# Moving the x loads, x1 stores and first-block stores of a tile loop from SyncE's DMA queue to GpSimd's

### What does this kernel compute?

```python
# L0_attn_u: (1, 8192, 4096) float32
x = L0_attn_u
x = x + _layernorm(_L0_attn_ref(_layernorm(x), ...))   # S4 layer: a causal convolution of length 4096 along each row, plus D * u
x = x + _layernorm(_L0_ffn_ref(_layernorm(x), ...))    # 4096 x 4096 product, plus bias and two low-rank (LoRA) products

def _L0_attn_ref(u, ...):
    K = _s4_kernel(Lambda, p, q, B, Ct, step, L)
    y = irfft(rfft(u, n=2*L) * rfft(K, n=2*L), n=2*L)[..., :L]
    return y + D[0] * u

def _L0_ffn_ref(x, gate, kernel, bias, lora_A, lora_B, lora_A_shared, lora_B_shared):
    base_out = x @ kernel + bias
    # A_eff, B_eff: the low-rank factors chosen by gate
    return base_out + (x @ A_eff^T) @ B_eff^T + (x @ lora_A_shared^T) @ lora_B_shared^T
```

### What was edited?

SyncE keeps the load of tile 2 and the transposes of the loop. The other x loads, all x1 stores and all first-block stores become GpSimd's, in its program order: the store of tile 0 and the load of tile 3 ahead of the weight loads of the first block, the rest between the 32 weight loads of the first block and those of the second. The loads of tiles 3 to 7 signal new semaphores (`d_ug`), which VectorE waits on. The conditions that each transfer waits for are the same.

```diff
--- before.py
+++ after.py
@@ -198,6 +198,7 @@
         d_band, d_bias = sem("d_band"), sem("d_bias")
         d_la, d_lb, d_lsh = sem("d_la"), sem("d_lb"), sem("d_lsh")
         d_u = [sem(f"d_u{i}") for i in range(3)]
+        d_ug = [sem(f"d_ug{i}") for i in range(3)]
         d_x1out = [sem(f"d_x1out{i}") for i in range(3)]
         d_f0 = [sem("d_f00"), sem("d_f01")]
         d_w5, d_w6 = [sem(f"d_w5{i}") for i in range(4)], [sem(f"d_w6{i}") for i in range(4)]
@@ -323,25 +324,13 @@
             s.wait_ge(d_bias, 48)
             s.dma_start(out=bstk[96:98, :], in_=bias_scr).then_inc(d_bias, 16)
 
-            for i in range(TT + 3):
-                if i + 2 < TT:
-                    if i >= 1:
-                        s.wait_ge(d_x1out[(i - 1) % 3], 16 * ((i - 1) // 3 + 1))
-                        s.wait_ge(a_n2, i)
-                    s.dma_start(out=xb[(i + 2) % 3][:, :], in_=u[P * (i + 2):P * (i + 3), :]).then_inc(d_u[(i + 2) % 3], 16)
+            s.dma_start(out=xb[2][:, :], in_=u[2 * P:3 * P, :]).then_inc(d_u[2], 16)
+            for i in range(TT):
                 if i + 1 < TT:
                     if i == 3:
                         s.wait_ge(t_lb, 8)
                     transpose1(i + 1)
-                if i < TT:
-                    s.wait_ge(v_x1, 2 * (i + 1))
-                    s.dma_start(out=x1_scr[P * i:P * i + P, :], in_=xb[i % 3][:, :]).then_inc(d_x1out[i % 3], 16)
-                if i >= 3:
-                    t2 = i - 3
-                    s.wait_ge(v_f0, t2 + 1)
-                    s.dma_start(out=f_scr[P * t2:P * t2 + P, 0:512], in_=fst0[t2 % 2][:, :]).then_inc(d_f0[t2 % 2], 16)
-                if i < TT:
-                    transpose2(i)
+                transpose2(i)
 
             for oc in range(1, NF):
                 for t2 in range(TT):
@@ -395,9 +384,34 @@
             g.wait_ge(d_band, 16)
             for k in range(4):
                 g.dma_start(out=lbt[:, D * k:D * k + D], in_=lora_bt[P * k:P * k + P, :]).then_inc(d_lb, 16)
+
+            def load_u(t_i):
+                g.wait_ge(d_x1out[t_i % 3], 16 * ((t_i - 3) // 3 + 1))
+                g.wait_ge(a_n2, t_i - 2)
+                g.dma_start(out=xb[t_i % 3][:, :], in_=u[P * t_i:P * (t_i + 1), :]).then_inc(d_ug[t_i % 3], 16)
+
+            def store_x1(t_i):
+                g.wait_ge(v_x1, 2 * (t_i + 1))
+                g.dma_start(out=x1_scr[P * t_i:P * t_i + P, :], in_=xb[t_i % 3][:, :]).then_inc(d_x1out[t_i % 3], 16)
+
+            def store_f0(t2):
+                g.wait_ge(v_f0, t2 + 1)
+                g.dma_start(out=f_scr[P * t2:P * t2 + P, 0:512], in_=fst0[t2 % 2][:, :]).then_inc(d_f0[t2 % 2], 16)
+
+            store_x1(0)
+            load_u(3)
             n5 = 0
             for kg in range(6 * FC):
                 oc, f = kg // FC, kg % FC
+                if kg == FC:
+                    store_x1(1)
+                    for i in range(2, TT + 3):
+                        if i + 2 < TT:
+                            load_u(i + 2)
+                        if i < TT:
+                            store_x1(i)
+                        if i >= 3:
+                            store_f0(i - 3)
                 if oc == NF and f == 0:
                     for f6 in range(FC):
                         g.dma_start(out=w6[:, 512 * f6:512 * f6 + 512],
@@ -724,7 +738,10 @@
 
             def bn_piece(t_i, gg):
                 if gg == 0:
-                    v.wait_ge(d_u[t_i % 3], 16 * (t_i // 3 + 1))
+                    if t_i < 3:
+                        v.wait_ge(d_u[t_i], 16)
+                    else:
+                        v.wait_ge(d_ug[t_i % 3], 16 * (t_i // 3))
                     if t_i >= 2:
                         v.wait_ge(v_l1, L1 * (t_i - 2) + 1)
                 v.bn_stats(out=bnst[t_i % 2][:, 6 * gg:6 * gg + 6], in_=xb[t_i % 3][:, CH * gg:CH * gg + CH]).then_inc(v_bn, 1)
```

### What did one profiled run look like?

How to read it: one execution, slowest core, us unless ns; L and a number is a source line. 1 busy time by engine, 2 the same in 40 slices (tenths; PEclk the granted TensorE clock), 3 DMA queues, 4 the chain that set the end, 5 groups by cost and what they waited for, 6 DMA issues and landing times.

```text
span 736.6 us, 9845 instructions; the slowest of 8 cores (725.6 to 736.6 us)
## 1 busy us (share of the span) xinstructions
PE 607.0 (82%) x3255; PEld 315.5 (43%) x3255; DVE 252.7 (34%) x614; ACT 251.8 (34%) x461; POOL 141.9 (19%) x270
## 2 busy tenths in 40 slices
PE   0875135745797689999999999999999999999991
PEld 0863024514454345444444444444444444444440
DVE  4445717624866765100030030030030044443343
ACT  1032816654877786400030030030030033333333
POOL 0201000800000000086433434449420000000000
PEclk9987657876987898999999999999999999999997
DMA  6996999999899866689999879889999089999996
GB/s 187 192 165 119 184 253 264 168 189 327 218 267 270 261 118 186 200 131 140 162 209 165 102 167 143 102 154 165 156 192 273 15 203 313 294 293 297 291 287 232
DMA packets 125287, 148.37 MB, mean 201 GB/s; under 512 B 77651, under 2 KB 110868, under 8 KB 120084
## 3 DMA queue, kind: packets, MB, share of 16 engines
q1 hardware_dynamic: 83062, 105.27, 50.7%
q0 software_dynamic: 42176, 42.48, 42.1%
HBM read 129.23 MB, written 44.06 MB: 235 GB/s over the span
## 4 chain that ended last, share of the span: by engine, by line
PE 53%; DMA 20%; DVE 11%; ACT 7%; issue 4%; SPq 4%; DVEq 0%; ACTq 0%
PE pffn L585 26%; DMA fr<-f_scr 10%; PE pffn L611 5%; PE pconv L498 4%; DMA n2fm<-n1b 4%; PE pff L524 4%; PE pffn L592 4%; SPq L314 3%; DVE x1a L916 3%; ACT n1b L946 2%; DVE bnst L730 2%; DMA xb<-u 2%; DVE x1b L916 2%; PE pst L488 2%; DMA x1a<-x_scr 2%
## 5 line engine op out<-in xcount | busy, mean ns | idle before, releaser
L585 PE MATMUL pffn<-lbuf,n2fm 128*128 128x512 bf16 x896 | 194.0, 379 | 0.0
L410 POOL DMA_DIRECT2D lbuf<-wk x192 | 102.4, 617 | 350.6 <-PE pff L524 171.7
L585 PEld LDWEIGHTS pffn<-lbuf,n2fm 128*128 128x128 bf16 x896 | 87.7, 98 | 105.7
L611 PE MATMUL pffn<-w,n2fm 128*128 128x512 bf16 x512 | 113.1, 379 | 0.0
L885 DVE TENSOR_SCALAR_CACHE_REDUCE fst<-pffn 128x512 f32<-128x512 f32 x32 | 22.1, 692 | 205.7 <-PE pffn L596 205.7
L1017 ACT ACTIVATE fjunk<-fst 128x512 bf16<-128x512 f32 x32 | 20.1, 630 | 205.0 <-DVE fst L885 205.0
L611 PEld LDWEIGHTS pffn<-w,n2fm 128*128 128x128 bf16 x512 | 50.0, 98 | 60.5
L488 PE MATMUL pst<-n2fm,rb 128*128 128x128 bf16 x224 | 27.6, 260 | 54.0 <-DMA n2fm<-n1b 52.9
L821 DVE SCALAR_TENSOR_TENSOR ya<-xb,ds,pconv 128x512 f32<-128x512 f32 x64 | 47.8, 747 | 55.2 <-PE pconv L503 32.8
L524 PE MATMUL pff<-lbuf,n2fm 128*128 128x512 bf16 x256 | 56.5, 379 | 1.8 <-DVE fst L857 1.1
L498 PE MATMUL pconv<-tb,n2fm 128*128 128x512 bf16 (+3 forms) x256 | 57.2, 356 | 0.0
(11 more groups left out here) (176 smaller groups left out, 568.4 us busy)
## 6 DMA issues: line engine op xcount, KB each, us to landing
lbuf<-wk POOLq DMA_DIRECT2D x192, 128.0 KB, 12.2
xb<-u SPq DMA_DIRECT2D x8, 2048.0 KB, 11.0
x_scr<-xb SPq DMA_DIRECT2D x8, 2048.0 KB, 7.2
f_scr<-fst SPq DMA_DIRECT2D x40, 256.0 KB, 7.4
x1a<-x_scr SPq DMA_DIRECT2D x5, 2048.0 KB, 10.5
fr<-f_scr SPq DMA_DIRECT2D x8, 1280.0 KB, 12.0
y<-x1a SPq DMA_DIRECT2D x20, 512.0 KB, 7.3
w<-wk POOLq DMA_DIRECT2D x64, 128.0 KB, 11.3
```

The source lines that it names most:

```text
L410: g.dma_start(out=lbuf[:, 512 * f:512 * f + 512], in_=wk[P * f:P * f + P, col0:col0 + 512]).then_inc(d_w[f], 16)
L585: i = t.matmul(out=pffn[t2][:, :], lhsT=fmcol(f, t2), rhs=lbuf[:, 512 * f:512 * f + 512], start=(f == 0), stop=False)
L611: t.matmul(out=pffn[n % 8][:, :], lhsT=fmcol(f, t2), rhs=wsrc[:, 512 * f:512 * f + 512], start=(f == 0), stop=False)
```

### What were the times without the change?

| what | value |
|---|---|
| times of three runs | 738.62, 742.83, 744.19 us (median 742.83) |
| span of the profiled execution, slowest core | 736.6 us (cores 725.6 to 736.6) |
| TensorE busy | 607.0 us (82%) |
| VectorE, ScalarE, GpSimd busy | 252.7, 251.8, 141.9 us |
| granted TensorE clock, median of each die | 0.917 and 0.916 |
| chain that ended last, by engine | PE 53%, DMA 20%, DVE 11%, ACT 7%, issue 4%, SPq 4% |
| SyncE stores x1 of tile 1, transposes its LN2, loads x of tile 4 | issued at 125.51, 134.49 to 156.54, 156.70 us |
| in a later tile, SyncE stores x1, transposes, loads x | issued at 224.03, 228.26 to 235.56, 235.72 us |
| VectorE waits for the x load of tile 4 | until 171.66 us |

### What did the forecast say?

The prediction took TensorE to bound the kernel from the tile loop's end onward. Late weights (8 us) plus tile 4's late load (5 us) made 13 us, 742.8 to about 756 us; it predicted 755 us, range 746 to 767.

### Faster or slower?

Slower: a run takes 16.6% more time than it did.

The changed kernel took 866 us (861.1 and 871.4 us) against 743 us for the kernel before: 1.166 times as long, 95% interval 1.157 to 1.175.

A forecast was written before the change was run, and what follows sets the result against it.

The forecast's parts named there:

- The weights of the second block come about 8 us late: End of tile loop: first weight load waits behind GpSimd's last first-block store, moving from 315.7 to about 323.3 us; cost 8 us.
- The load of tile 4 comes late: Early tile loop: tile 1's store leaves behind 32 weight loads, so this load issues at 163 us, not 156.70; about 5 us.
- From tile 3 on nothing much changes: Later tile loop: x loads go out about 7 us sooner, but no later tile is seen waiting for x; small gain.
- The strongest way to faster: SyncE's queue: with transposes alone, slow ones shorten by some 20 us in all, giving about 735 us; faster had chance 0.06.

### Why the prediction had the direction and missed the size

The main cause: of the 127 us by which the loop grew on the slowest core, 98 (77 to 88 on the other cores) lie between LN2's transpose of tile 2 and that of tile 5, where ScalarE's second layernorm result releases a transpose in SyncE's queue and a 2 MB x load in GpSimd's within half a microsecond. The 16 DMA engines then work on both at once, and both crawl: at the median of the loop x loads land in 29.5 us instead of 10.4 and LN2's transposes in 24.2 instead of 8.8, and TensorE waits 130 us for LN2's transposes instead of 8. One added wait, which holds the load until that transpose has landed and leaves it in GpSimd's queue, took the kernel from 866 to 785 us, and that stretch from 174.5 to 82.4; with the transpose held until the load was under way the kernel took 794 us.

- *The weights of the second block come about 8 us late, all on the path to the end.* Right. They stand behind the last store of the first block in GpSimd's order; TensorE waited 7.8 us for the first of them. With the stores left in SyncE's queue that wait is gone.
- *The load of tile 4 comes late because the store of tile 1 moves behind 32 weight loads, about 5 us.* Right in kind, too small. The store left at 152.4 us as its place says, but took 25.7 us to land, behind the weight loads and beside a transpose that was under way. The load went out at 178.7 us (163 forecast), and LN2's transpose of tile 2 is 16.7 us late, where the step had 5. The step took the store's 6 to 7 us from a queue in which it never ran beside a transpose.
- *From tile 3 on nothing much changes: loads go out about 7 us sooner, no tile waits for its x, and the transposes are held by ScalarE's results or their own length.* This is the step that failed, and by it 98 us were missed: it took the transposes' length as fixed, and they took 24.2 us at the median instead of 8.8. It counted who waits for an x load, and not what the load, released sooner, runs beside. In SyncE's queue program order kept transposes and big transfers apart; the change took that order away and put nothing in its place. The warning stood in the profile of before: LN2's transpose of tile 1, the one that ran beside GpSimd's weight loads, held its queue for 22 us, where those of tiles 2 to 7 took 5 to 7.
- *The strongest way to faster: transposes alone in SyncE's queue get shorter.* It did not happen. That 22 us transpose was slow because of the weight loads that the DMA engines carried beside it, not because of its queue, and held it for 26 us in the changed kernel. With a queue to themselves the transposes got longer.
- The range, 746 to 767 us, held only delays of issue. It had no room for transfers that take three times as long.

The Trainium skill, page "DMA: Bandwidth & Descriptors", section "Issuing engines are not separate DMA queues", says that DMAs issued by different engines run on the same 16 DMA engines and interleave, and that issuing from several engines saves only issue time. The runs agree: an issue takes about 0.5 us here, and moving three kinds of transfer off SyncE gained nothing. Its section "Queues, rings and completion order" says that each DMA engine goes round-robin between its queues, a whole packet of typically several descriptors at a time. For the weight loads beside a transpose the trace agrees, almost one for one (changed kernel, 156 to 166 us):

```profile
q0 software_dynamic: 1669, 1.52, 90.6%
q1 hardware_dynamic: 1667, 0.43, 30.8%
```

With 16 KB packets it comes out otherwise. From the load's first packet to its landing (198.5 to 229.8 us):

```profile
q1 hardware_dynamic: 1324, 0.34, 65.6%
q0 software_dynamic: 210, 2.85, 55.2%
```

That is six packets of the transpose for one of the load and the stores, and both are far slower than alone. The count by itself need not go against the rule, as a packet in that section can hold several descriptors; the speed does. By an estimate from the kernel before, a load (10.4 us) and a transpose (8.8 us) that share fairly would be through in about 19 us, the sum of their times. At 1,667 packets in 10 us the 4,096 of a transpose need some 25 us, so fair sharing explains the transpose that held its queue for 26 us beside 32 weight loads, but not the one that held it for 43 us beside one 2 MB load and one store.

What is shown: it needs both streams in flight at once, a queue of ScalarE's does it as well as GpSimd's (843 us), and a load that goes out ahead of the transpose, by 0.6 us or by 3 to 5, does little harm. Stores do it too: with the stores alone moved the kernel took 785 us. With the loads alone moved it took 747 us: their store's landing, and no longer the LN2 result, released them some 3 us after the transpose, and their first packets came when at least 3,912 of its 4,096 were through. In the changed kernel they came after 1,592 to 1,912. That this count divides the cheap meetings from the dear ones was read off the traces afterwards; no run was made to test it. That 4 KB packets in place of 16 KB about double the rate of the mixture (800 us for the kernel) rests on one stretch of one run. What stays open is what inside the DMA engines makes the mixture so slow; no run looked there.

### What carries over to other kernels?

A queue is also a schedule: before transfers are moved to another engine's queue, list which of them the one queue's order kept apart, and see which event will release each afterwards. Two transfers that one event releases in two queues meet each time: here in all three tiles. A few microseconds between them can be enough, as with the loads alone moved, but such a distance is luck and not order: in the kernel with the stores alone moved and in the one with the load held back, eight x1 stores of the loop's middle went out about 2 us behind a transpose, and two of them still met it and took over 20 us instead of 11. Before pricing a transfer in its new place, look in the trace for one that already runs beside foreign traffic and use its duration; where a collision cannot be avoided, a wait that lets one finish, or the big one go first, costs far less.

### What did the runs show of the hardware that was not expected?

A 1 MB transpose and a 2 MB load of another queue, issued within half a microsecond of each other, with a 2 MB store behind the load, moved 93 GB/s over 60 us and 56 GB/s over the worst 10, against 235 GB/s for the same kind of pair one behind the other in one queue and 253 GB/s for a pair in two queues with the load ahead. During the mixture the DMA engines count as fully busy, so the DMA row of a profile does not tell it from good work; the GB/s row does. From busy share and count (an estimate), a 256-byte packet of the transpose took some 250 ns in the worst 10 us, against 22 ns where the load's packets had not yet come.
